# Six local-attention and feed-forward layers on one core: a new order of operations on every engine, with the keys projected four tiles ahead

**Trace summary.** The page is one execution under the profiler, slowest core; times in us unless marked ns, Lnnn a source line. Parts: engine busy times, 40 slices in busy tenths (PEclk is TensorE's granted clock), DMA queues, the critical chain, the costliest instruction groups (busy, mean ns, idle before and its releaser), DMA issues. The chain is left out here.

```text
span 5249.7 us, 164537 instructions
## 1 busy us (share of the span) xinstructions
PE 4577.8 (87%) x71292; PEld 2647.3 (50%) x71292; DVE 3638.7 (69%) x5228; ACT 3233.7 (62%) x4275; POOL 2203.1 (42%) x1271
## 2 busy tenths in 40 slices
PE   6999999778889889998998599689889888888997
PEld 2433334345555555555555234355555555555554
DVE  4877777267777777777776286477777777777773
ACT  1766656356666676666666156366766666676663
POOL 1111100055555565555654110265555555555551
PEclk6999999799999999999999689799999999999998
DMA  3212110012222222222222220122222222222221
GB/s 76 43 39 41 35 21 3 32 50 60 73 63 70 67 71 62 66 70 61 71 65 54 42 44 2 46 66 71 63 64 67 61 72 65 70 65 69 66 62 33
DMA packets 199210, 291.83 MB, mean 56 GB/s; under 512 B 53252, under 2 KB 75008, under 8 KB 197888
## 3 DMA queue, kind: packets, MB, share of 16 engines
q1 hardware_dynamic: 196744, 277.86, 21.2%
q10 hardware_dynamic: 1728, 3.15, 0.4%
HBM read 65.11 MB, written 13.63 MB: 15 GB/s over the span
## 5 line engine op out<-in xcount | busy, mean ns | idle before, releaser
L1147 PE MATMUL ps<-l_wqk,l_xa 128*128 128x512 f32 x1536 | 813.5, 656 | 83.3 <-DVE l_rs L1565 46.1
L1522 POOL TENSOR_TENSOR l_pn<-l_pe,l_rl 128x1024 f32<-128x1024 f32 x192 | 365.3, 1903 | 912.7 <-DVE l_rl L1603 912.7
L691 DVE TENSOR_REDUCE a_pm<-ps 128x1 f32<-128x512 f32 (+3 forms) x912 | 567.0, 658 | 213.5 <-PE ps L585 210.1
L789 ACT ACTIVATE a_pt<-ps 128x512 f32<-128x512 f32 x864 | 482.5, 600 | 329.2 <-PE ps L591 323.6
L1383 ACT ACTIVATE ps<-l_lmask 128x1024 f32<-128x1024 bf16 x192 | 197.4, 1028 | 544.3 <-DVE l_ot L1612 544.3
L1302 PE MATMUL ps<-l_lnx,l_w 128*128 128x512 f32 (+1 forms) x576 | 338.9, 672 | 219.8 <-ACT l_gl L1470 206.9
L1601 DVE TENSOR_REDUCE l_lsum<-l_pe 128x16 f32<-128x1024 f32 x192 | 234.2, 1220 | 404.9 <-ACT l_pe L1429 404.9
L1147 PEld LDWEIGHTS ps<-l_wqk,l_xa 128*128 128x128 f32 x1536 | 300.4, 207 | 424.5 <-issue 335.5
L1513 POOL TENSOR_TENSOR l_qkn<-l_rc,l_rn 128x1024 f32<-128x1024 f32 x192 | 386.1, 2011 | 279.4 <-DVE l_rn L1583 279.4
L1565 DVE TENSOR_TENSOR l_rs<-ps,l_tab 128x512 f32<-128x512 f32 x768 | 490.9, 681 | 0.0
L1505 POOL TENSOR_TENSOR l_rc<-l_rc,l_rs 128x1024 f32<-128x1024 f32 x192 | 453.9, 2364 | 41.5 <-DVE l_rs L1565 41.5
(11 more groups left out here) (223 smaller groups left out, 9144.7 us busy)
## 6 DMA issues: line engine op xcount, KB each, us to landing
l_vw<-l_vrow SPq DMA_DIRECT2D x1152, 128.0 KB
l_vw<-l_vrow SPq DMA_DIRECT2D x768, 64.0 KB
l_wqk<-in_lWqkv SPq DMA_DIRECT2D x24, 512.0 KB, 4.0
scratch<-a_parts SPq DMA_DIRECT2D x12, 768.0 KB, 4.8
a_qs<-scratch SPq DMA_DIRECT2D x72, 128.0 KB
a_ks<-scratch SPq DMA_DIRECT2D x60, 128.0 KB
l_wv<-in_lWv SPq DMA_DIRECT2D x12, 512.0 KB, 3.3
l_wo<-in_lWo SPq DMA_DIRECT2D x12, 512.0 KB, 4.7
```

What stands on the lines that cost most here:

```text
L691: nc.vector.tensor_reduce(to, src, AX.X, ALU.max).then_inc(s1_free, 1)
L789: nc.scalar.activation(pt[:, K % 3, n - GROUPS[k][0], :], ps[:, 3 + N2 % 3, :], ACT.Exp).then_inc(s2_free, 1)
L1147: last = nc.tensor.matmul(ps[:, x, :], xa[:, u, o:o + P], wqk[:, a * INNER + x * CH:a * INNER + (x + 1) * CH], start=True, stop=True)
L1522: nc.gpsimd.tensor_tensor(pn[:, :, :], pe_[:, :, :], rl[:].unsqueeze(2).to_broadcast([P, LH, 2 * WIN]), ALU.mult).then_inc(N["p_done"], 1)
```

**Starting point.**

| what | value |
|---|---|
| time, median of 3 runs (lowest to highest) | 5244.99 us (5243.79 to 5270.32) |
| profiled execution: its own time, its span | 5251.49 us, 5249.7 us |
| mean granted TensorE clock | 0.933 |
| busy over the span: TensorE, Vector, Scalar, GpSimd | 4577.8, 3638.7, 3233.7, 2203.1 us |
| busy in 2000 to 2400 us, mid-stage: TensorE, Vector, Scalar, GpSimd | 359.7, 294.2, 274.7, 227.1 us of 400 |
| granted TensorE clock in 2000 to 2400 us | 0.97 |
| turns in 2000 to 2330 us (one mask copy of 1.03 us each) | 18 |

**Task.**

```python
for i in range(6):                       # _L0_ffn_ref: run twice, on x of (2, 1024, 128)
    x = attn_layer(shift_tokens(x), Wqkv[i], q_scale[i], k_scale[i], Wo[i]) + x
    x = ffn_layer(shift_tokens(x), ln_g[i], ln_b[i], W1[i], b1[i], W2[i], b2[i]) + x

def attn_layer(x, Wqkv, qs, ksc, Wo):    # 16 heads of 64
    q, k, v = split(x @ Wqkv)
    q = l2norm(q) * qs
    k = l2norm(k) * ksc
    q = q * cos * scale + rotate_half(q) * sin * scale
    k = k * cos / scale + rotate_half(k) * sin / scale
    # windows of 32 queries look at their own 32 keys and the 32 before
    sim = where(mask, -max, einsum('bhwie,bhwje->bhwij', q, look(k)) * 8)
    return merge_heads(einsum('bhwij,bhwje->bhwie', softmax(sim), look(v))) @ Wo

def ffn_layer(x, g, bln, W1, b1, W2, b2):
    xn = layer_norm(x) * g + bln
    a, gate = split(xn @ W1 + b1)
    return a * gelu(gate) @ W2 + b2

# the whole: causal attention a, layers, causal attention b, the same layers again
x = x + attn_a(layernorm(x)); x = x + layers(layernorm(x))
x = x + attn_b(layernorm(x)); x = x + layers(layernorm(x))
```

**Change tried.** The lists of a turn are put in a new order on TensorE, Scalar, GpSimd and Vector. The keys are now projected four tiles ahead, in the same turn as the queries of that tile, and the queries are transposed three tiles ahead at the end of the turn. The output projection stands at the turn's end. The feed-forward's second half matmul (`other`) and the variance move from the end of turn i to the start of turn i+1. Some waits on semaphores move along with the operations (the one for weighing into the query projection, the one for the scores into the value projection), and the loop's turns run from 8 to 23 with one more turn ahead of the loop. The operations, their shapes and their number for each tile are as before. The four lists under `for i in turns` in the diff are those of TensorE, Scalar, GpSimd and Vector.

```diff
-                BEFORE = range(-4, 7)
-                TURNS = range(7, 23)
+                BEFORE = range(-4, 8)
+                TURNS = range(8, 24)
...
                             def next_weights(i):
...
                                     return
-                                if i == 7:
+                                if i == 8:
                                     sp.wait_ge(*done("tables_done", 6))
...
                             def project_qk(t, a):
...
                                 for x in range(2):
+                                    if x == 1 and a == 0:
+                                        weigh_may_start(t - 4)
                                     last = nc.tensor.matmul(ps[:, x, :], xa[:, u, o:o + P],
...
                             def project_v(t):
...
                                 for x in range(2):
+                                    if x == 1:
+                                        scores_may_start(t - 1)
                                     last = nc.tensor.matmul(ps[:, x, :], xa[:, u, o:o + P], wv[:, x * CH:(x + 1) * CH], start=True, stop=True)
...
                             def scores_may_start(t):
-                                if t < 0:
+                                if not 0 <= t < tiles:
                                     return
...
                             def transpose_q(t):
...
                                 for x in range(8):
-                                    if x == 7:
-                                        scores_may_start(t - 1)
                                     last = nc.tensor.transpose(ps[:, 2 + x // 4, (x % 4) * P:(x % 4 + 1) * P],
...
                             def score(t):
...
                                     return
-                                if t + 1 >= tiles:
+                                if not 0 <= t + 1 < tiles:
                                     scores_may_start(t)
...
                             def weigh(t):
...
                                     return
-                                if not 0 <= t - 2 < tiles:
+                                if not 0 <= t + 4 < tiles:
                                     weigh_may_start(t)
...
                             def project(i):
...
                                 for g in range(4 * half, 4 * half + 4):
-                                    if g % 4 == 3:
-                                        weigh_may_start(i)
                                     last = nc.tensor.matmul(ps[:, 6, 0:2 * P], wo[:, g, :], ot[:, n % 2, g, :], start=g == 0, stop=g == LH // 2 - 1,
...
                             def ln_variance(i):
...
                                 pe.wait_ge(*done("squared", c + 1))
+                                pe.wait_ge(*done("out_done", c))
                                 for x in range(4):
...
                             def ln_spread(i):
...
                                 pe.wait_ge(*done("diag_done", c + 1))
-                                pe.wait_ge(*done("out_done", c))
                                 nc.tensor.matmul(ps[:, 7, :], ones_w[:], lns[:], start=True, stop=True).then_inc(N["spread_ready"], 1)
...
                             def output(i):
...
                                 if not (final and c == 3):
-                                    pe.wait_ge(*done("dev_done", c + 2))
+                                    pe.wait_ge(*done("centred", c + 2))
                                 pe.wait_ge(IN["w2_in"], 48 * (L + first + c // 4 + 1))
...
                             for i in turns:
-                                project_qk(i + 3, 1)
-                                ln_mean(i)
-                                ln_spread(i)
-                                transpose_q(i + 2)
-                                score(i + 1)
+                                ln_variance(i - 1)
+                                other(i - 1)
                                 transpose_k(i + 2)
                                 project_v(i + 2)
+                                score(i + 1)
+                                transpose_p(i)
+                                ln_spread(i)
+                                project_qk(i + 4, 0)
+                                ln_mean(i)
+                                weigh(i)
                                 gate(i)
-                                transpose_p(i)
-                                project_qk(i + 4, 0)
+                                output(i)
+                                transpose_q(i + 3)
+                                project_qk(i + 4, 1)
                                 project(i)
-                                ln_variance(i)
-                                weigh(i)
-                                other(i)
-                                output(i)
...
                             for i in turns:
-                                take_weighed(i - 1)
                                 place_mask(i + 1)
-                                square_qk(i + 3, 1)
-                                place_q(i + 2)
-                                ln_square(i)
                                 place_k(i + 2)
+                                ln_deviation(i - 1)
                                 place_v(i + 2)
-                                exponentials(i + 1)
+                                deviations(i + 3)
                                 place_p(i)
                                 square_qk(i + 4, 0)
-                                deviations(i + 3)
-                                ln_deviation(i)
+                                exponentials(i + 1)
                                 gelu(i)
+                                ln_square(i)
+                                square_qk(i + 4, 1)
+                                place_q(i + 3)
+                                take_weighed(i)
...
                             for i in turns:
-                                add_rotated(i + 3, 1)
-                                next_table(i + 3, 1)
                                 normalise(i + 1)
-                                scale_to_unit(i + 3, 0)
-                                scale_to_unit(i + 3, 1)
                                 add_rotated(i + 4, 0)
                                 next_table(i + 4, 0)
+                                add_rotated(i + 4, 1)
+                                next_table(i + 4, 1)
+                                scale_to_unit(i + 4, 0)
+                                scale_to_unit(i + 4, 1)
...
                             for i in turns:
-                                take_weighed(i - 1)
-                                ln_centre(i)
-                                ln_scale(i)
-                                rotate_qk(i + 3, 1)
-                                subtract_maxima(i + 1)
-                                sum_qk(i + 3, 1)
+                                rotate_qk(i + 4, 0)
                                 sums(i + 1)
-                                rotate_qk(i + 4, 0)
-                                reciprocal_norms(i + 3)
+                                stream(i)
+                                take_weighed(i)
+                                rotate_qk(i + 4, 1)
+                                sum_qk(i + 4, 1)
+                                sum_qk(i + 4, 0)
                                 ln_factors(i)
+                                product(i)
                                 take_projected(i)
-                                sum_qk(i + 4, 0)
-                                product(i)
-                                stream(i)
+                                subtract_maxima(i + 2)
+                                reciprocal_norms(i + 4)
+                                ln_centre(i + 1)
+                                ln_scale(i + 1)
...
```

**Forecast.** A loop through TensorE (7.3 us), Scalar (1.3) and Vector (8.9) was taken to bound a turn at 17.5 us; against 18.3 that saves 155 us over 192 turns; with a little given back, 5105 us, range 4990 to 5230.

**After the run.** Run time went down by 4.0%.

The changed kernel takes 5045.38 us (median of 4 runs, 5042.88 to 5046.62); the kernel before, beside it, 5253.23 us. The ratio is 0.960, 95% interval 0.9571 to 0.9629: 208 us less. The profiled execution has a span of 5043.5 us and a mean granted TensorE clock of 0.939 (before 5249.7 us and 0.933).

A forecast was written before the change was run, and what follows sets the result against it.

The forecast's parts named there:

- The gelu wait of 206.9 us vanishes: TensorE's wait between gate matmul and second half, 1.3 us a turn in mid-layer, should vanish with that half moved a turn later.
- Weighing now waits for the subtraction of the maxima: On TensorE, scores come later and weighing sooner after them, so weighing waits for Vector's maxima and subtraction, behind both sums of squares.
- 8.9 with gaps: Vector's share of the loop: rotation 2.5, two sums 2.4, maxima and subtraction 2.4, product and residual 1.0 us, plus gaps.
- A turn takes 17.5 us: Forecast length of a layer-stage turn after the change: TensorE 7.3, Scalar's square 1.3 with gaps, Vector 8.9 us with gaps.
- a loop from TensorE through Scalar's squares and Vector's subtraction back to TensorE: TensorE from released banks to the key projection's end, Scalar's square, Vector's rotation to subtraction, then weighing: 17.5 us a turn.
- A turn took 18.3 us before: Assumed length of each of the 192 layer-stage turns before the change; against 17.5 us it gave a saving of 0.8 us.
- The other side: Slower case, chance 0.13: layer norm, product and residual delay the subtraction another microsecond, query rotation late; turn 18.7, kernel about 5320 us.

**Why the kernel became faster, and where the prediction was right or wrong.**

The main cause is that TensorE no longer stands still for gelu; moved by itself, this gave 114 of the 208 us. Before, it issued the gate matmul and had nothing behind it in its order but the second half matmul, which has to wait until Scalar has loaded gelu's table and read the bank: 206.9 us of waits in 134 places, and behind some of them stretches at a lower clock. Now the second half comes in the next turn, under transposes, key projection and output projection, and that wait is 4.7 us. With this one matmul put back behind the gate, all else in the new order, the kernel took 5606 us, about 550 us more than changed and 339 us more than before. So without it the new order loses. This overstates what the wait cost in the old order: in the new one Scalar does the exponentials ahead of gelu, and the wait was 306.7 us in 144 places, 2.1 us on average against 1.5.

It is not the whole of it. With the second half matmul deferred to the next turn in the old order, and nothing else changed, the kernel took 5152.5 us, a ratio of 0.978, where the full change has 0.960. In the old order the removed wait mostly came back elsewhere: the key projection waited 120.3 us for Vector's rotation of the queries, and the layer norm's mean matmul 48.5 us for Vector's product. The same trace shows what the old order kept: Vector waited 434.5 us for the exponentials with the query rotation behind them in its list, and Scalar's mask copy 402.0 us for Vector's copy of the weighed values. In the changed kernel these are 9.1 and 4.6 us:

```profile
L1601 DVE TENSOR_REDUCE l_lsum<-l_pe 128x16 f32<-128x1024 f32 x192 | 232.8, 1213 | 9.1 <-ACT l_pe L1429 9.1
```

These two waits went, but Scalar's squares of queries and keys now wait 687.8 us for TensorE instead of 105.6: an engine that is not the slowest still waits, in another place. That the two waits are what held TensorE in the old order is argued from the traces; which of the moved operations brings the last 94 us or so is not shown.

Point by point, against the prediction (5105 us, 4990 to 5230, faster by 140 us):

- *The gelu wait of 206.9 us vanishes.* Right: 4.7 us. It was put at 1.3 us a turn in mid-layer; the trace has 38.5 us in 600 us, 1.2 us a turn. It is not worth its full length: removed alone it gave 114 us, and between the profiled executions of that run and of the kernel before, 98 us apart, TensorE's idle time fell by only 43 us.
- *Weighing now waits for the subtraction of the maxima.* Right, with 112.7 us in 127 places, at most 1.0 us each, so in about two of three turns. The sizes hold in the turn looked at: from the end of the key squares to the end of the subtraction the trace has 8.4 us (2101.76 to 2110.19) where 8.9 with gaps was forecast.
- *A turn takes 17.5 us, set by a loop from TensorE through Scalar's squares and Vector's subtraction back to TensorE.* Close: over two layers, from one load of the output weights to the second one after it, the changed kernel takes 570.50 us (1401.88 to 1972.38), 17.83 us a turn of 32; with SyncE's wait for the output weights one turn later, which takes a stall away, one layer takes 277.55 us, 17.35 us a turn.
- *A turn took 18.3 us before.* This step failed. It came from 18 mask copies in a stretch of 330 us: a whole number, in a stretch that isn't a whole number of turns. The same loads in the kernel before, two layers apart, give 605.46 us, 18.92 us a turn. 18.92 less 17.83 over 192 turns is 209 us, and 208 were measured. The forecast of 140 us was too small by this term above all. That it came as near as it did is in part luck: both lengths were put too short, by 0.6 us before and by 0.3 us after, and in the difference these errors partly cancel. With 18.92 us for the turn before, the same loop would have promised about 270 us. The loads, one of the changed kernel and two of the kernel before:

```profile
1401.88 0.40 SPq L992 DMA_DIRECT2D l_wo<-in_lWo  x1
```

```profile
1423.81 0.40 SPq L992 DMA_DIRECT2D l_wo<-in_lWo  x1
...
2029.27 0.40 SPq L992 DMA_DIRECT2D l_wo<-in_lWo  x1
```

- *Left out: the clock.* TensorE's busy time fell by 63.5 us with the same matmuls, nearly a third of the gain (mean granted clock 0.939 against 0.933). In the kernel before, a wait of 1.74 us for gelu that ended at 2108.05 is followed by granted clocks well under 1, in the last row 0.50, which is 1.2 GHz:

```profile
2104.00:2108.00 4.00, 2.31 (x130) 1.96 (x128) 3.63 (x8) 3.94 (x6) 2.38 (x2) 1.00 0.09 20
2108.00:2110.00 2.00, 1.95 (x3) 0.76 (x4) 1.75 (x3) 0.48 (x1) 2.00 (x2) 0.67 0.51 121
2110.00:2112.00 2.00, 2.00 (x4) 0.86 (x3) 0.91 (x2) 0.99 (x1) 2.00 (x2) 0.50 0.63 174
```

- *Left out: SyncE's order.* The output projection at the turn's end delays the release of the output weights, and SyncE's wait for that stands ahead of the moves of the values. Once a layer Scalar then waited for these moves (6.87 us in the layer looked at) and TensorE for Scalar (4.42 us), and TensorE went on at a clock of 0.50. With that wait one turn later the kernel took 4976.5 us, about 80 us less. The Trainium skill ("DMA: Bandwidth & Descriptors", Anatomy of one DMA — SWDGE (gpsimd) path) says that the DMA engines don't wait on semaphores and that the wait is the issuing sequencer's; the trace agrees: the moves are issued 0.44 us behind the load that had waited.
- *The other side, a turn of 18.7 us, because the subtraction and the query rotation come late.* It did not happen. A like length came by another way: with the scores ahead of the value projection the kernel took 5295.3 us, and there the second half of the query projection, and weighing behind it, waited for Scalar's copy of the transposed probabilities (89.1 us in 66 places). This is a chain that the loop had left out, and that ends 0.35 us ahead of the subtraction in the changed kernel.

**What to carry to other kernels.**

Where an engine hands a result over and its next instruction needs the answer, put at least the answer's time of other work between them; the wait is paid twice where TensorE's clock falls behind it (with the matmul put back in the new order, 380 us of idle time and 193 us of slower matmuls). Check afterwards what else was tuned to the old order: a semaphore wait ahead of a weight load holds every transfer that the same engine issues behind it. And take the length of a turn from two like events many turns apart, never from a count in a short stretch.

**What the runs showed of the hardware.**

- Standstills of one to two microseconds can bring TensorE's clock down, but not each of them does. In 1900 to 2500 us of the kernel before, TensorE waited 24 times for gelu (38.5 us in all). Cut into stretches of 4 us for reading, the granted clock is under 1.00 in 17 of 150, which are nine falls; each of the nine comes with one of these waits, of 1.73 or 1.74 us, while other waits of the same length had no fall behind them. With waits of 2.1 us on average (306.7 us in 144 places, the matmul put back in the new order) the mean granted clock in 1600 to 2400 us was 0.95 where the changed kernel has 0.99.
- A change of Scalar's function cost 1.28 us of table load, and gelu started 0.01 us behind it (2114.89 plus 1.28 against 2116.18). The Trainium skill ("ScalarE: Activation LUTs", What ACT_TABLE_LOAD costs) gives the same 1283 ns and a drain of 1380 ns beside it for every switch. No such pause stands between the exponentials' end (2114.87) and the load, nor behind it; here the measurement decides, and a switch costs 1.28 us.
